# Loads of a fused attention and ternary FFN kernel put in another order, two constants made on chip, Q computed ahead of K

**Profiler page.** The page is one execution under the profiler, slowest core; times in us unless marked ns, Lnnn a source line. Parts: engine busy times, 40 slices in busy tenths (PEclk is TensorE's granted clock), DMA queues, the critical chain, the costliest instruction groups (busy, mean ns, idle before and its releaser), DMA issues.

```text
span 153.2 us, 2074 instructions; the slowest of 8 cores (147.7 to 153.2 us)
## 1 busy us (share of the span) xinstructions
PE 109.9 (72%) x738; PEld 67.2 (44%) x738; DVE 122.0 (80%) x223; ACT 78.9 (51%) x122; POOL 28.9 (19%) x37
## 2 busy tenths in 40 slices
PE   0002849998562547698779899449987999999970
PEld 0001529977221223222221443027876688787720
DVE  0602768884992997899999799959999999999961
ACT  3005716548544525674695335549997885634000
POOL 3540000000480921090000002010002221311230
PEclk9999999999998557659986999955999999999997
DMA  3968999848789817139997000000003321333003
GB/s 107 144 118 234 283 223 251 173 148 159 132 130 316 143 25 109 30 32 176 165 169 148 0 4 0 0 0 0 0 4 56 53 32 26 53 53 58 0 0 107
DMA packets 8423, 14.80 MB, mean 97 GB/s; under 512 B 1029, under 2 KB 4164, under 8 KB 8158
## 3 DMA queue, kind: packets, MB, share of 16 engines
q0 software_dynamic: 4128, 7.52, 31.4%
q1 hardware_dynamic: 4286, 7.16, 17.0%
HBM read 18.49 MB, written 1.19 MB: 128 GB/s over the span
## 4 chain that ended last, share of the span: by engine, by line
PE 40%; DVE 23%; DMA 19%; SPq 6%; ACT 4%; issue 4%; POOL 1%; ACTq 0%
PE ps L703 12%; DMA wq_s<-in_wq 12%; PE ps L907 8%; PE ps L797 7%; DMA kst<-k_dram 5%; PE ps L696 3%; PE ps L785 3%; DMA k_dram<-kstage 3%; DVE mx L586 3%; ACT big L378 3%; DVE qd L469 3%; DVE qd L461 3%; DVE qd L496 2%; DVE mrow L593 2%; SPq L228 2%
## 5 line engine op out<-in xcount | busy, mean ns | idle before, releaser
L344 ACT ACTIVATE qa<-w_ffn 128x1024 bf16<-128x1024 bf16 x24 | 25.1, 1053 | 20.1 <-DMA w_ffn<-in_w_all 20.1
L353 ACT ACTIVATE qs<-ps 128x1024 bf16<-128x1024 f32 x24 | 24.5, 1021 | 11.3 <-PE ps L696 11.0
L696 PE MATMUL ps<-qa,block 128*128 128x512 bf16 x48 | 17.2, 446 | 17.7 <-ACT qa L344 14.5
L703 PE MATMUL ps<-ctx_s,w_ffn 128*128 128x200 f16 x256 | 24.9, 256 | 1.6 <-DVE big L651 1.6
L703 PEld LDWEIGHTS ps<-ctx_s,w_ffn 128*128 128x128 bf16 x256 | 23.1, 101 | 4.5 <-DVE w_ffn L475 2.0
L273 POOL DMA_DIRECT2D w_ffn<-in_w_all x12 | 9.0, 755 | 44.8 <-DMA qst<-q_dram 30.4
L586 DVE TENSOR_REDUCE mx<-ps 100x2 f32<-100x722 f32 x16 | 13.5, 900 | 4.3 <-PE ps L764 4.2
L500 DVE TENSOR_TENSOR qd<-qd,qs 128x1024 bf16<-128x1024 bf16 x24 | 16.6, 692 | 0.0
L496 DVE TENSOR_TENSOR qd<-qa,qs 128x1024 bf16<-128x1024 bf16 x24 | 16.6, 691 | 0.0
L469 DVE TENSOR_TENSOR qd<-qd,w_ffn 128x1024 bf16<-128x1024 bf16 x24 | 16.6, 691 | 0.0
L764 PE MATMUL ps<-kst,qst 101*100 101x361 f16 x32 | 9.2, 397 | 10.3 <-DVE mx L586 4.2
(11 more groups left out here) (67 smaller groups left out, 136.5 us busy)
## 6 DMA issues: line engine op xcount, KB each, us to landing
w_ffn<-in_w_all POOLq DMA_DIRECT2D x12, 512.0 KB, 12.2
ctx_s<-in_ctxT SPq DMA_DIRECT2D x2, 722.0 KB, 13.2
ctx_s<-ctx_s POOLq DMA_DIRECT2D x6, 200.0 KB, 3.1
wq_s<-in_wq SPq DMA_DIRECT2D x1, 1024.0 KB, 18.0
wo_s<-in_wo SPq DMA_DIRECT2D x1, 1024.0 KB, 8.7
qst<-q_dram SPq DMA_DIRECT2D x6, 100.0 KB, 3.8
kst<-k_dram SPq DMA_DIRECT2D x6, 90.2 KB, 4.9
xs<-in_x SPq DMA_DIRECT2D x2, 200.0 KB
```

Of the source, the lines that this page charges most:

```text
L344: A(qa[:, u % RING, :], w_ffn[:, u, :], ACT.Abs, scale=2.0).then_inc(abs_done, 1)
L353: A(qs[:, u % RING, :], ps_scale, ACT.Copy).then_inc(scale_done, 1)
L696: last = nc.tensor.matmul(ps[:, e, :], block64[:, :], qa[:, u % RING, e * 512:(e + 1) * 512], start=True, stop=True)
L703: last = nc.tensor.matmul(dst, left, right, start=(i == 0), stop=(i == len(pairs) - 1))
```

**Old kernel.**

- time, median of 3 (range): 154.42 us (153.84 to 155.08)
- profiled execution: 155.11 us, span 153.2 us on the slowest core (147.7 to 153.2 over the cores)
- busy share of the span: VectorE 80%, TensorE 72%, ScalarE 51%, GpSimd 19%
- chain of waits: TensorE 40%, VectorE 23%, DMA 19%, of it the load of wq 12%
- ScalarE for one unit (mean): Abs 1.053 us, copy of the sums 1.021 us
- VectorE for one unit (mean): 0.426 + 0.691 + 0.692 + 0.690 + 0.691 us, and 0.693 us from unit 4 on
- DMA queues: GpSimd's 7.52 MB, 31.4% of 16 engines; sync's 7.16 MB, 17.0%

**Computes.**

```python
# x (16,100,512), ctx (16,361,512); 16 query heads, 4 key/value heads, head size 32
q = layernorm(x)
Q, K, V = q @ Wq, ctx @ Wk, ctx @ Wv
scores = Q.K / sqrt(32) + alibi, masked; w = softmax(scores)
x = x + (w.V) @ Wo
z = layernorm(x)
wg, wp = ternary(w_gate_up), ternary(w_proj)     # bf16, groups of 64
#   scale = max(mean(|w| of the group), 1e-8); w + (clip(round(w/scale), -1, 1)*scale - w)
gate, up = split(z @ wg.T)
h = silu(gate) * up
x = x + rms_norm(h) @ wp.T
```

**Patch.** The sync engine's queue loads x, the first weight unit in fp32, wq, mask, two small key tables, wk, the context of batch 0, wv, and then the context of batch 1 with no wait for that of batch 0. The block matrix and the identity are made by memsets and an affine_select. GpSimd's queue loads unit 1 alone, units 2 and 3 ahead of the layernorm statistics, the rest after. TensorE computes Q before K of batch 0, and the tables move units: after K of batch 0 TensorE has done 3 units where it had 4, and does two after K of batch 1 where it did one. ScalarE's entries are unchanged.

```diff
-DVE_AT = {"k0": 2, "q": 3, "k1": 4, "rows": 5, ...
+DVE_AT = {"k0": 2, "q": 2, "k1": 3, "rows": 5, ...
 ACT_AT = {"k0": 2, "q": 3, "k1": 4, "v": 5, "cols0": 9, "cols1": 10, "sums1": 12, "z": 15}
-PE_AT = {"k0": 2, "qq": 3, "q": 4, "k1": 5, ...
+PE_AT = {"k0": 1, "qq": 2, "q": 3, "k1": 5, ...
+        w0f = big[:, 2 * UNIT:3 * UNIT]
 @block.sync
-            sp.dma_start(block64[:, :], block_h).then_inc(block_ld, 16)
-            sp.dma_start(ident[:, :], ident_h).then_inc(ident_ld, 16)
+            sp.dma_start(w0f, w_all[0]).then_inc(w0_ld, 16)
+            sp.dma_start(wq_s[:, :, :], wq).then_inc(wq_ld, 16)
             sp.dma_start(mask8[:, :, :].rearrange("p b s -> p (b s)"), mask.to_broadcast([P, B * SK])
                          ).then_inc(mask_ld, 16)
+            sp.dma_start(kaux_s[ROW_AUX:ROWS, :], kaux).then_inc(kaux_ld, 16)
+            sp.dma_start(kcol_s[ROW_AUX:ROWS, :], kcol).then_inc(kcol_ld, 16)
             sp.dma_start(wk_s[:, :, :], wk).then_inc(wk_ld, 16)
             sp.dma_start(ctx_s[:, 0, :, :], ctxT[0]).then_inc(ctx_ld[0], 16)
-            sp.dma_start(wq_s[:, :, :], wq).then_inc(wq_ld, 16)
-            sp.dma_start(kaux_s[ROW_AUX:ROWS, :], kaux).then_inc(kaux_ld, 16)
-            sp.dma_start(kcol_s[ROW_AUX:ROWS, :], kcol).then_inc(kcol_ld, 16)
             sp.dma_start(wv_s[:, :, :], wv).then_inc(wv_ld, 16)
-            sp.wait_ge(ctx_ld[0], 16)
             sp.dma_start(ctx_s[:, 1, :, :], ctxT[1]).then_inc(ctx_ld[1], 16)
...
-            write_k(0)
             write_q(0)
             write_q(1)
+            write_k(0)
+            read_q(0)
             for b in range(B):
                 key_rows(b)
             read_k(0)
-            read_q(0)
             write_k(1)
 @block.gpsimd
+            pool.dma_start(w_ffn[:, 1, :], w_all[1]).then_inc(raw_ld[0], 16)
             nc.gpsimd.memset(minus_half[:, :], -0.5).then_inc(set_done, 1)
             nc.gpsimd.memset(onesf[:, :], 1.0).then_inc(set_done, 1)
-            fetch(0)
+            fetch(1)
             pool.wait_ge(set_done, 2)
+            nc.gpsimd.affine_select(out=ident[:, :], in_=onesf[:, :], pattern=[[-1, P]], compare_op=ALU.is_equal,
+                                    fill=0.0, base=0, channel_multiplier=1).then_inc(ident_done, 1)
...
-            for i in range(1, 2 * EARLY):
+            for i in range(2, 2 * EARLY):
                 fetch(i)
 @block.scalar
+                    if u == 0:
+                        act.wait_ge(w0_ld, 16)
+                        A(qa[:, 0, :], w0f, ACT.Abs, scale=2.0).then_inc(abs_done, 1)
+                        A(w_ffn[:, 0, :], w0f, ACT.Copy).then_inc(w0_done, 1)
+                        continue
...
+            size_to(1)
+            quant_to(1)
+            for b in range(B):
+                turned(b)
             size_to(2)
-            quant_to(1)
-            for b in range(B):
-                turned(b)
             quant_to(ACT_AT["k0"])
-            k_high(0)
-            size_to(2 * EARLY)
-            quant_to(ACT_AT["q"])
+            size_to(3)
             for b in range(B):
                 act.wait_ge(q_ps, HPG)
                 A(qstage[:, b, 0, :]..., ps_q[:, :, b * SQ:(b + 1) * SQ],
                   ACT.Copy, scale=SCORE_SCALE).then_inc(qh_done, 1)
+            size_to(2 * EARLY)
+            k_high(0)
+            quant_to(ACT_AT["q"])
             quant_to(ACT_AT["k1"])
             size_to(2 * EARLY + 1)
             values(0)
 @block.vector
+            V.memset(block64[:, :], 0.0).then_inc(block_set, 1)
+            dve.wait_ge(block_set, 1)
+            for low in (0, P // 2):
+                V.memset(block64[low:low + P // 2, low:low + P // 2], 2.0 ** -7).then_inc(block_done, 1)
             for step in (statistics, aggregate, z_of):
                 for b in range(B):
                     step(b)
+            quant_to(DVE_AT["k0"])
             mask_float()
             mask_some()
-            quant_to(1)
-            quant_to(DVE_AT["k0"])
             key_factors()
             key_rows()
-            k_low(0)
             quant_to(DVE_AT["q"])
             ...  # the low half of Q
+            k_low(0)
             quant_to(DVE_AT["k1"])
             k_low(1)
             quant_to(DVE_AT["rows"])
 @block.tensor
-            pe.wait_ge(ident_ld, 16)
             quant_to(1)
+            pe.wait_ge(ident_done, 1)
             for b in range(B):
                 turn(b, 4 + b)
             quant_to(PE_AT["k0"])
-            pe.wait_ge(wk_ld, 16)
-            keys(0)
             pe.wait_ge(wq_ld, 16)
             pe.wait_ge(z1_done, B)
             ...  # Q, with quant_to(PE_AT["qq"]) after its second part
+            pe.wait_ge(wk_ld, 16)
+            keys(0)
             quant_to(PE_AT["q"])
             pe.wait_ge(wv_ld, 16)
             values(0)
             keys(1)
             quant_to(PE_AT["k1"])
             values(1)
```

More of the change, by code:

```diff
@@ L58 @@
 AUX = ROWS - ROW_AUX
-DVE_AT = {"k0": 2, "q": 3, "k1": 4, "rows": 5, "sums0": 10, "o0": 12, "sums1": 12, "o1": 13, "x1": 14, "z": 14,
+DVE_AT = {"k0": 2, "q": 2, "k1": 3, "rows": 5, "sums0": 10, "o0": 12, "sums1": 12, "o1": 13, "x1": 14, "z": 14,
           "ffn": 16}
 ACT_AT = {"k0": 2, "q": 3, "k1": 4, "v": 5, "cols0": 9, "cols1": 10, "sums1": 12, "z": 15}
-PE_AT = {"k0": 2, "qq": 3, "q": 4, "k1": 5, "cols0": 10, "sums1": 13, "o0": 14, "z": 16}
+PE_AT = {"k0": 1, "qq": 2, "q": 3, "k1": 5, "cols0": 10, "sums1": 13, "o0": 14, "z": 16}
 def gate_unit(m):
@@ L80, in ffn_target, with xattn_ffn @@
     return max(even, needed if half else 0)
-def xattn_ffn(nc, x, ctxT, mask, wq, wk, wv, wo, w_all, qaux, kaux, kcol, ident_h, block_h, out):
+def xattn_ffn(nc, x, ctxT, mask, wq, wk, wv, wo, w_all, qaux, kaux, kcol, out):
     with ExitStack() as ctx:
@@ L166, in many @@
             return [sem(n) for n in names.split()]
-        ident_ld, block_ld, mask_ld, kaux_ld, kcol_ld, set_done = many(
-            "ident_ld block_ld mask_ld kaux_ld kcol_ld set_done")
+        mask_ld, kaux_ld, kcol_ld, set_done, block_set, block_done, ident_done, w0_ld, w0_done = many(
+            "mask_ld kaux_ld kcol_ld set_done block_set block_done ident_done w0_ld w0_done")
         mask_f, some_done, factor_done, mterm_done, krow_done = many(
@@ L389, in z_high @@
                   ).then_inc(zh_done, 1)
-            size_to(2)
+            size_to(1)
             quant_to(1)
@@ L394, in _ @@
                 turned(b)
+            size_to(2)
             quant_to(ACT_AT["k0"])
-            k_high(0)
-            size_to(2 * EARLY)
-            quant_to(ACT_AT["q"])
+            size_to(3)
             for b in range(B):
@@ L460, in signed @@
                     dve.wait_ge(kept_done, u + 1)
+                    if u == 0:
+                        dve.wait_ge(w0_done, 1)
                     V.scalar_tensor_tensor(out=d, in0=w_ffn[:, u, :].bitcast(U32), scalar=SIGNS, in1=d,
@@ L693, in quant_to @@
                     else:
-                        pe.wait_ge(block_ld, 16)
+                        pe.wait_ge(block_done, 2)
                     for e in range(2):
@@ L945, in constants @@
     kcol[2, 2] = MASK_K
[L946 to L949, removed]
+    return {"qaux": qaux.reshape(ROW_MAX - ROW_AUX, NH * SQ), "kaux": kaux, "kcol": kcol}
 def layouts(x, ctx_2048, mask_BxS2_bf1, L0_xattn_Wq, L0_xattn_Wk, L0_xattn_Wv, L0_xattn_Wo,
```

**Estimate beforehand.** Front bound by its loads; maxima of batch 0 and the read of K of batch 1 end near 52 us against 48.9 us, 2 to 3 us lost, partly made up by less crowded reads: 156.3 us, range 152.6 to 158.8 us.

**After the run.** The kernel now needs 2.6% more time.

The changed kernel takes 158.52 us (median of 4 runs, 157.97 to 159.0); the kernel before takes 154.39 us in the same comparison. The ratio is 1.0264 with a 95% interval of 1.021 to 1.0318: 4.1 us slower. The profiled execution took 159.0 us, and its longest span is 156.6 us, on core 7 (before: 153.2 us, on core 5).

What follows compares the result with a forecast made beforehand.

Steps and rivals of the forecast that it cites:

- the landing of the context: Loads of the front: K of batch 0 at about 25 us, 7 us later, with the context behind wq and fp32 weights.
- the first fetches split: Strongest opposite case, with small constant loads gone too: loads finish 3 us sooner, time 152.5 us; chance of faster 0.25.
- one rate: Sync engine's queue: some 0.15 MB per us, from wq's end at 22.9 us to K of batch 1 at 31.9 us.
- The units behind K of batch 1: TensorE and VectorE: K's low part at about 39.5, not 35.2 us; maxima start near 45, not 40.2, end near 52 us.
- Q, computed ahead of K: Front: Q about 5 us earlier, a gain lost because the score rows need K too.
- A shift at the end of the front: Read of K of batch 1, landing at 48.9 us: a shift there reaches the end nearly whole through softmax and FFN.

**Why the prediction was wrong.**

The way was right and the size was not: 156.3 us was forecast, 1.9 us more than before, and 4.1 us more were measured (158.52 us, near the top of the stated range). The step that failed is the landing of the context, put at about 25 us and measured at 27.4 us, because an earlier weight fetch on the other queue was counted as a gain.

**The main cause is one that the prediction had counted as a gain.** The change issues GpSimd's fetch of weight units 2 and 3 at 2.2 us; before, it was issued behind the layernorm statistics, at 7.2 us. With this fetch alone moved up in the kernel before, the time was 158.3 us, a ratio of 1.0243. With it alone put back in the change, the ratio fell from 1.0264 to 1.0105, about 2.5 of the 4.1 us. With only the on-chip constants, the fp32 unit and the new fetches added to the kernel before, it was 158.32 us; with the fetch put back there, 154.03 us. The prediction spoke of "the first fetches split" only as a way to a faster time.

**How it costs.** The profile counts the packets of both queues against the same 16 DMA engines, and the front of the kernel waits for the sync engine's queue: context, wq, wk. In the kernel before, GpSimd's queue goes nearly silent between its first fetch and the next ones, which are issued behind the statistics from 7.2 us on: from 9 to 13 us on the slowest core it moved 0.03 MB and the sync engine's queue 0.71 MB. With the fetch moved up alone it was 0.20 MB and 0.10 MB. From 9 to 19 us the sync engine's queue moved 1.99 MB and GpSimd's 0.32 MB in the kernel before, 1.02 and 0.70 MB with the fetch moved up alone, 1.00 and 0.57 MB in the changed kernel. So 0.25 to 0.38 MB more of weights that are needed only later went with about 1 MB less of loads that are needed now. The last of context and wq then arrived late: in the kernel before Q began at 22.9 us, with the fetch moved up alone at 26.5 us; in the change, where the two loads have changed places, K of batch 0 began at 27.6 us. It is not only the slowest core: over the eight cores the sync engine's queue moved 1.87 to 2.21 MB in these 10 us before and 0.98 to 1.38 MB in the change.

That the fetch is the cause is shown by moving it both ways; how it takes so much is not. The two queues together moved less, 1.56 MB against 2.31 MB, so it is not a trade of byte for byte. On the changed kernel's slowest core the drop came from 13 to 19 us, when the sync engine's queue moved 0.24 MB (1.28 MB before) and GpSimd's 0.37 MB (0.28 MB before).

The Trainium skill, DMA: Bandwidth & Descriptors, section "Issuing engines are not separate DMA queues", says that DMAs from different engines end up on the same 16 DMA engines and interleave there. By that rule the trace agrees: the sync engine's share of those engines' time fell from 66.1% to 40.3% as GpSimd's rose from 21.4% to 50.1%.

**The landing of the context was priced by bytes at one rate.** The prediction took the bytes that its own queue has ahead of it beyond those ahead of wq before, 0.4 MB, at 0.15 MB per us, and got about 25 us; it landed at 27.4 us. The rate does not come out of the stretch that the prediction names for it: from 22.9 to 31.9 us the sync engine's queue moved 1.00 MB, 0.11 MB per us, while GpSimd's moved 0.84 MB. And it is no constant: from 9 to 19 us the same queue moved 0.20 MB per us in the kernel before and 0.10 in the change. With the fetch put back in the change the context landed at 21.0 us on the slowest core, with the same bytes ahead of it.

What the 512 KB of fp32 weights on the sync engine's queue cost the change in time stays open. In the kernel before, with the late fetch, they cost nothing (154.03 us, ratio 0.9976). Taking them off the sync engine's queue in the change brought the context in at 21.1 us, but the first unit then came late on GpSimd's queue (15.2 us) and held up Q and K, and the kernel took 159.29 us.

A further part had no term at all. The eight matmuls of K of batch 0, which stand on the chain of waits in the change, took 4.36 us where they took 2.67 us before. TensorE had stood idle for 3.26 us ahead of them, and the granted clock of the stretch from 27.5 to 32 us read 0.71, 0.50 (the level of 1.2 GHz) and 0.65 in its three thirds, against 1.00 (2.4 GHz) before. With the fetch moved up alone they took 5.15 us at a granted clock of 1.00, so the clock in these rows does not explain all of it.

**The units behind K of batch 1 delay more than they cost.** The prediction moved two units of weight work between K of batch 1 and the maxima and let their delay reach the end. The delay was read rightly: K's low half began 3.4 us after its matmuls ended (40.80 against 37.44 us; about 4 were forecast, 0.6 before), and VectorE had two units, 5.5 us, ahead of the score maxima (5.8 forecast). But moved alone in the kernel before, they cost 0.3% (0.9993 to 1.007). VectorE had stood idle for 3.0 us ahead of the first maximum of batch 1 (the ninth of all), and a later start fills this gap before it reaches the end. In the full change no such gap is left. There the units put back took the ratio from 1.0264 to 1.0189, about 1.2 us, though the two intervals overlap; in the profile the ninth maximum ended 1.5 us sooner (52.74 against 54.26 us). That would fit two delays that meet in one gap, so that their costs do not add.

**Right:** that Q, computed ahead of K, would gain nothing. Q began 7.7 us earlier (15.2 against 22.9 us; 5 were forecast) and bought nothing, since the score rows need K too. A shift at the end of the front did reach the end of the kernel nearly whole, as forecast: the ninth maximum ended 3.5 us later and the longest span grew by 3.4 us.

**What stays open.** With the fetch put back the change is still 1.05% slower (0.44 to 1.67%), and with the units put back as well 0.71% (0.29 to 1.14%). The constants on chip and the fp32 unit cost nothing in the kernel before (0.9946 to 1.0006), which points for the rest to the order of the loads and to Q ahead of K, but no run tried these alone. One thing seen there: the write of Q to DRAM, which now comes while other loads still run, took 5.29 us on the chain with the fetch put back and 6.21 us with the units put back too; the median of those writes before was 3.2 us. That it is the cause was not tried, and in the profiled executions of these two runs the ninth maximum ended at 50.38 and 50.75 us, no later than before (50.74 us).

**What to carry to other kernels.**

Look at both queues in the window in which the front waits for loads: a pause in one queue can be what feeds the other, and a fetch that is "free" because its data comes early may be paid for by the load that everything waits for. Issue loads that are not needed yet behind the ones that the front waits for, or let them wait for something that comes at the right time. Before a delay is charged to the end, look for idle time of the same engine further on that will take it up. And when a run takes a load away to test it, read from its trace whether the wait for that load ended sooner: the time alone can hide that another wait took its place.

**What the runs showed of the hardware that was not expected.**

The loads of the same program arrive at very different times on different cores, and the slowest core sets the time. With the constants and the fp32 unit on the late fetch, the queues of core 0 from 8 to 12 us show 393 GB/s and those of core 1 show 93 GB/s, with GpSimd's queue nearly silent on both:

```profile
DMA packets 361, 1.57 MB, mean 393 GB/s; under 512 B 40, under 2 KB 48, under 8 KB 288
...
q1 hardware_dynamic: 353, 1.56, 100.5%
```

```profile
DMA packets 264, 0.37 MB, mean 93 GB/s; under 512 B 39, under 2 KB 149, under 8 KB 264
...
q1 hardware_dynamic: 253, 0.37, 71.3%
```

In the profiled execution of the changed kernel it is one core of each pair that is late (cores 4 to 7 span 149.3, 156.5, 148.8 and 156.6 us); spans and mean granted clock of the first four:

```profile
core 0: 148.5 us, clock 0.920
core 1: 155.7 us, clock 0.912
core 2: 148.8 us, clock 0.908
core 3: 155.8 us, clock 0.899
```

Which core is late changes: in another execution of the same kernel core 2 spanned 156.4 us and core 3 150.2 us.

The Trainium skill, HBM Reference, section "Specifications (TRN2)", says that two cores of a pair share the bandwidth of one HBM domain, and that each gets about 358 GB/s when both stream. The shares here, 393 and 93 GB/s over those 4 us, are far from even; why one core of a pair falls behind was not tried. The whole change cost the late cores most: its quick ones span 148.5 to 149.3 us, where the quickest cores of the kernel before span 147.7 to 149.1 us. With the fetch alone moved up in the kernel before, the quick ones lost too: they span 150.6 to 153.9 us.
